# Graph attention in float32: the batch loop written out, x loaded first in each batch, each score issued ahead of its transposes

## The diff under test

All engines: the loop over batches 1 to 6 is written out in the program, so batch numbers are constants, and the semaphore increments behind the `apart` waits are gone. SyncE: the four loads of the next batch's x stand ahead of `spread(b, "q", 1)` instead of behind it. TensorE: in each group, the score of a unit stands ahead of the transposes that it followed, and ahead of their waits. The groups, the work and the buffers are the same.

```diff
-    def wait_for(eng, semaphore, count, apart=False):
-
-        if isinstance(count, int) and count <= 0:
-            return
-        eng.wait_ge(semaphore, count)
-        if apart:
-            eng.sem_inc(wait_passed, 1)
+    def wait_for(eng, semaphore, count):
+
+        if count > 0:
+            eng.wait_ge(semaphore, count)
...
-            def batch(b, first=False, last=False):
-                spread(b, "q", 1)
+            def batch(b, first, last):
                 if not last:
                     for q in range(QUARTERS):
                         load_x(b + 1, q)
+                spread(b, "q", 1)
                 if not first:
                     store_y(b - 1, 1, 0)
...
-                    wait_for(pe, block_taken, U * b + u, apart=True)
+                    score_ahead(u + AHEAD)
+                    wait_for(pe, block_taken, U * b + u)
                     if n > 0 or not first:
                         for what, arg, off in prep_of(n - 1, first, last) if n > 0 else prep_of(GROUPS - 1, False, False):
-                            prep_bank_free(b + off - (n == 0), what, arg, apart=True)
+                            prep_bank_free(b + off - (n == 0), what, arg)
                     transposes(b, u)
-                    score_ahead(u + AHEAD)
-                    wait_for(pe, attn_ready, GROUPS * b + n - 1, apart=True)
+                    score_ahead(u + AHEAD + 1)
+                    wait_for(pe, attn_ready, GROUPS * b + n - 1)
                     transposes(b, u + 1)
-                    score_ahead(u + AHEAD + 1)
-                    wait_for(pe, block_taken, U * b + u + 1, apart=True)
+                    score_ahead(u + AHEAD + 2)
+                    wait_for(pe, block_taken, U * b + u + 1)
                     transposes(b, u + 2)
-                    score_ahead(u + AHEAD + 2)
-                    wait_for(pe, block_taken, U * b + u + 2, apart=True)
+                    score_ahead(u + AHEAD + 3)
+                    wait_for(pe, block_taken, U * b + u + 2)
                     transposes(b, u + 3)
-                    score_ahead(u + AHEAD + 3)
 
                     wait_for(pe, block_taken, U * b + u + 3)
                     for what, arg, off in prep_of(n, first, last):
...
-            batch(0, first=True)
-            with pe.Fori(1, B - 1) as b:
-                batch(b)
-            batch(B - 1, last=True)
+            for b in range(B):
+                batch(b, b == 0, b == B - 1)
```

More of the change, by code:

```diff
@@ L158, in graph_attention @@
         attn_ready = sem("attn_ready")
-        wait_passed = sem("wait_passed")
         def unit(u):
@@ L169, in is_first @@
         def is_first(b, what, arg):
-            return isinstance(b, int) and b == 0 and (what, arg) in FIRST_SPLIT
+            return b == 0 and (what, arg) in FIRST_SPLIT
         def split_for(b, what, arg):
@@ L187, in normalise_x @@
         def normalise_x(eng, b, q):
-            wait_for(eng, rstd_ready, nth(b, "h", q), apart=True)
+            wait_for(eng, rstd_ready, nth(b, "h", q))
             for t in range(2):
@@ L212, in spread @@
             def spread(b, what, arg):
-                wait_for(sp, split_ready, nth(b, what, arg), apart=True)
+                wait_for(sp, split_ready, nth(b, what, arg))
                 back = CU * (arg - 1) if what == "q" else HALVES * CU * (arg[0] - 1)
-                wait_for(sp, scores_ready, U * b + back, apart=True)
+                wait_for(sp, scores_ready, U * b + back)
                 for j in range(HG):
@@ L221, in load_x @@
             def load_x(b, q):
-                wait_for(sp, product["h"], nth(b - 1, "h", q), apart=True)
+                wait_for(sp, product["h"], nth(b - 1, "h", q))
                 sp.dma_start(xh[:, q, :, :], quarter_view(x, b, q)).then_inc(x_loaded[q], DMA)
@@ L227, in load_res @@
                 for p in range(2):
-                    wait_for(sp, y_stored[p], DMA * (2 * b + half), apart=True)
+                    wait_for(sp, y_stored[p], DMA * (2 * b + half))
                     sp.dma_start(res[:, p, :, :], quarter_view(x, b, 2 * half + p)).then_inc(res_loaded[p], DMA)
             def store_y(b, half, p):
-                wait_for(sp, y_ready, nth(b, "o", (half, p)), apart=True)
+                wait_for(sp, y_ready, nth(b, "o", (half, p)))
                 sp.dma_start(quarter_view(out, b, 2 * half + p), res[:, p, :, :]).then_inc(y_stored[p], DMA)
@@ L286, in batch @@
                 load_res(b, 1)
-            batch(0, first=True)
-            with sp.Fori(1, B - 1) as b:
-                batch(b)
-            batch(B - 1, last=True)
+            for b in range(B):
+                batch(b, b == 0, b == B - 1)
             store_y(B - 1, 1, 0)
@@ L325, in prep_product @@
                     half, pair = arg
-                    if isinstance(b, int) and b == 0:
+                    if b == 0:
                         pe.wait_ge(wo_loaded, DMA)
@@ L336, in prep_product, with prep_bank_free @@
                 mm.then_inc(product["qk" if what in "qk" else what], 1)
-            def prep_bank_free(b, what, arg, apart=False):
+            def prep_bank_free(b, what, arg):
                 free = {"h": h_ready, "q": split_ready, "k": split_ready, "v": v_ready, "o": y_ready}[what]
-                wait_for(pe, free, nth(b, what, arg), apart)
+                wait_for(pe, free, nth(b, what, arg))
             def score(b, u):
@@ L349, in score @@
                         wait_for(pe, spread_done[i], spreads(b, OPERANDS_FOR_CHUNK[u // CU], i))
-                if isinstance(b, int) and b == 0 and u < HG:
+                if b == 0 and u < HG:
                     pe.wait_ge(first_spread[j], 2 * len(FIRST_SPLIT) * DMA)
@@ L365, in transposes @@
                 if j in EARLY:
-                    wait_for(pe, exp_ready, len(EARLY) * (GROUPS * b + u // HG) + EARLY.index(j) + 1, apart=True)
+                    wait_for(pe, exp_ready, len(EARLY) * (GROUPS * b + u // HG) + EARLY.index(j) + 1)
                 else:
-                    wait_for(pe, shifted_ready, len(LATE) * (GROUPS * b + u // HG) + LATE.index(j) + 1, apart=True)
+                    wait_for(pe, shifted_ready, len(LATE) * (GROUPS * b + u // HG) + LATE.index(j) + 1)
                 banks = work[WORK_OF[j]]
@@ L475, in norm_step @@
                 elif step == 2:
-                    wait_for(dve, bn_done, nth(b, "h", q), apart=True)
+                    wait_for(dve, bn_done, nth(b, "h", q))
                     for t in range(2):
@@ L516, in mask_and_min @@
                 dve.wait_ge(mask_ready, half * QT + qt + 1)
-                if isinstance(b, int) and b == 0 and u == RING - len(FIRST_SPLIT):
+                if b == 0 and u == RING - len(FIRST_SPLIT):
                     for done in first_spread:
@@ L522, in mask_and_min @@
                 wait_for(dve, block_ready, 2 * (U * b + u + 1 - RING))
-                wait_for(dve, scores_ready, U * b + u + 1, apart=True)
+                wait_for(dve, scores_ready, U * b + u + 1)
                 slot = u % RING
@@ L669, in shift @@
             def shift(b, u):
-                wait_for(pool, masked_ready, U * b + u + 1, apart=True)
+                wait_for(pool, masked_ready, U * b + u + 1)
                 slot = u % RING
```

## What the kernel has to compute

```python
def _L0_gnn_ref(x, adj, Wq, bq, Wk, bk, Wv, bv, Wo, bo):
    B, N, D, H = (4, 1024, 256, 8)
    HD = D // H
    b, n, d = x.shape
    q = (x @ Wq + bq).reshape(b, n, H, HD)
    k = (x @ Wk + bk).reshape(b, n, H, HD)
    v = (x @ Wv + bv).reshape(b, n, H, HD)
    scores = jnp.einsum('bqhd,bkhd->bhqk', q, k) / jnp.sqrt(jnp.float32(HD))
    scores = scores + (1.0 - adj)[None, None, :, :] * -1000000000.0
    attn = jax.nn.softmax(scores, axis=-1)
    out = jnp.einsum('bhqk,bkhd->bqhd', attn, v).reshape(b, n, d)
    return out @ Wo + bo
h = jnp.maximum(_layernorm(x, axis=-1), 0.0)
x = x + _L0_gnn_ref(h, adj, Wq, bq, Wk, bk, Wv, bv, Wo, bo)
```

## Where the time went without the edit

| | |
|---|---|
| time, median of 3 runs | 1229.72 us (1225.02 to 1231.27) |
| the profiled execution | 1223.83 us, span 1222.0 us |
| mean granted TensorE clock | 0.973 of full speed |
| TensorE matmul busy | 1137.4 us (93%) |
| TensorE weight load busy | 878.8 us (72%) |
| VectorE busy | 885.9 us (72%) |
| ScalarE busy | 867.0 us (71%) |
| GpSimd busy | 1009.1 us (83%) |
| DMA queue, share of 16 engines | 30.6% |

### One profiled run, no edit

One profiled execution on the slowest core, in us unless ns is written; L12 is line 12 of the kernel. 1 busy time (PEld: TensorE's weight loads), 2 busy tenths in 40 slices (PEclk: granted clock), 3 DMA queues, 4 the chain that ended last, 5 costly groups with the idle time before them and its releaser, 6 DMA issues.

```text
span 1222.0 us, 52408 instructions
## 1 busy us (share of the span) xinstructions
PE 1137.4 (93%) x20608; PEld 878.8 (72%) x20608; DVE 885.9 (72%) x1610; ACT 867.0 (71%) x1121; POOL 1009.1 (83%) x1160
## 2 busy tenths in 40 slices
PE   5699998999889998899988999889998899999997
PEld 3477786777767777677766777667786677777876
DVE  4587776877668776687767877678776686777774
ACT  2587876777668786677866787667876678778784
POOL 2599887899678996699876998769987699888897
PEclk9799998999999999999998999999999999999999
DMA  7540503414125141342314323143221333224111
GB/s 223 164 104 22 126 27 104 125 45 105 39 80 131 38 105 38 94 117 55 88 38 111 100 70 73 39 113 97 72 71 54 105 90 76 66 80 106 38 29 54
DMA packets 70375, 101.17 MB, mean 83 GB/s; under 512 B 10496, under 2 KB 36352, under 8 KB 70144
## 3 DMA queue, kind: packets, MB, share of 16 engines
q1 hardware_dynamic: 70144, 97.82, 30.6%
HBM read 22.28 MB, written 8.39 MB: 25 GB/s over the span
## 4 chain that ended last, share of the span: by engine, by line
PE 85%; SPq 4%; issue 4%; DMA 3%; DVE 2%; ACT 1%; DVEq 0%; POOL 0%; ACTq 0%
PE work L373 23%; PE scores L358 22%; PE work L396 16%; PE work L314 10%; PE work L322 5%; PE work L334 4%; SPq L210 4%; PE work L388 3%; DMA xh<-in_x_dram 2%; PE work L307 1%; ACT probs_t L628 1%; DVE split L492 0%; ACT split L609 0%; DMA bk_sb<-in_L_gnn_bk_dram 0%; DVE res L509 0%
## 5 line engine op out<-in xcount | busy, mean ns | idle before, releaser
L525 DVE CUSTOM_DVE_ANT_0 ring<-scores,mask 128x1024 f32<-128x1024 f32 x512 | 604.6, 1220 | 158.3 <-PE scores L358 150.4
L373 PEld LDWEIGHTS work<-ident,ring 64*128 64x128 f32 x8192 | 337.8, 143 | 156.6 <-issue 130.0
L626 ACT COPY probs_t<-work 128x1024 f32<-128x1024 f32 x256 | 259.9, 1015 | 256.5 <-PE work L373 254.2
L373 PE MATMUL work<-ident,ring 64*128 64x64 f32 x8192 | 364.8, 229 | 54.3 <-DVE res L509 28.3
L673 POOL TENSOR_SCALAR ring<-ring,rowmin 128x1024 f32<-128x1024 f32 x256 | 287.4, 1123 | 148.4 <-DVE rowmin L525 136.9
L358 PE MATMUL scores<-k,q 64*128 64x512 f32 x2048 | 386.0, 450 | 14.0 <-DMA k<-ring 8.6
L681 POOL TENSOR_TENSOR pair_sum<-probs_t 128x512 f32<-128x512 f32 x256 | 328.4, 1283 | 0.0
L616 ACT ACTIVATE ring<-ring,rowmin 128x1024 f32<-128x1024 f32 x256 | 291.5, 1140 | 14.3 <-DVE rowmin L525 14.3
L628 ACT ACTIVATE probs_t<-work 128x1024 f32<-128x1024 f32 x256 | 262.7, 1026 | 25.0 <-PE work L373 24.1
L396 PE MATMUL work<-probs_t,v 128*32 128x128 f32 x8192 | 247.4, 273 | 0.0
L396 PEld LDWEIGHTS work<-probs_t,v 128*32 128x32 f32 x8192 | 226.5, 110 | 0.0
(11 more groups left out here) (41 smaller groups left out, 665.5 us busy)
## 6 DMA issues: line engine op xcount, KB each, us to landing
q<-split SPq DMA_DIRECT2D x248, 128.0 KB, 2.7
k<-split SPq DMA_DIRECT2D x240, 128.0 KB, 2.8
xh<-in_x_dram SPq DMA_DIRECT2D x32, 256.0 KB, 3.8
res<-in_x_dram SPq DMA_DIRECT2D x32, 256.0 KB, 2.8
out_dram<-res SPq DMA_DIRECT2D x32, 256.0 KB, 2.1
mask<-in_adj_dram SPq DMA_DIRECT2D x8, 512.0 KB, 7.3
k<-ring SPq DMA_DIRECT2D x16, 128.0 KB, 2.7
q<-ring SPq DMA_DIRECT2D x8, 128.0 KB, 2.7
```

What stands on the lines that cost most here:

```text
L373: mm = pe.transpose(banks[:, r, t * QP:(t + 1) * QP], ring[rows, u % RING, t * P:(t + 1) * P], ident[rows, rows])
L525: dve.tensor_tensor_reduce(ring[:, slot, :], scores[u % 2][:, :], mask[:, half * QT + qt, :], 1.0, 3.4e38, ALU.add, ALU.min, rowmin[:, slo ...
L626: act.copy(dst, work[WORK_OF[j]][:, :, :]).then_inc(block_taken, 1)
```

## Measured

Faster: a run takes 5.8% less time than it did.

The changed kernel took 1157.86 us (1156.26 to 1158.51, 4 runs) against 1230.49 us for the kernel before in the same comparison: ratio 0.9418, 95% interval 0.9392 to 0.9444. It is 5.8% faster, about 72 us. The profiled execution has a span of 1154.2 us and a mean granted clock of 0.994, where the one before had 1222.0 us and 0.973.

A forecast was written before the change was run, and what follows sets the result against it. The prediction took TensorE to bound the kernel where the change acts. From 1229.7 us it took 62 for holes and slow clock, added 4 for the new order and took 2 for increments: about 1169 us, range 1153 to 1190.

The forecast's parts named there:

- the x hole: TensorE's transposes wait for VectorE's output drain because x loads queue behind q copies: 28.3 us in six places, all to go.
- the branch back: At the loop's end TensorE waits 4.01 us before the first transposes; writing the loop out saves 19.7 us.
- all seven places of the 19.7 us: TensorE's waits released by nothing but issue, which the prediction put at the loop's five branches back.
- six x holes: Count from the row of transposes waiting for VectorE's output drain: 28.3 us in six places.
- a low clock behind each hole: Clock at 0.69 and 0.66 for about 5 us, 1.3 us lost each time; eleven stretches, 14 us.
- 2 us to the increments: Dropping the semaphore increments behind the waits may give back 2 us.
- the path to be TensorE's alone: TensorE bounds the kernel, busy 141.2 of 150 us in a middle batch; all 62 us saved lie on its path.
- The order: Scores ahead of transposes cost 4 us, at block waits in seven groups without a product; attend elsewhere loses nothing.
- The rival: Each of 128 groups pays a score's 0.7 us waiting for the third block: 90 us back, near 1258; slower's chance 0.02.
- 62, 4 and 2 us: Holes and slow clock save 62 us, the new order costs 4, dropped increments give back 2.
- the x term: Loading x first removes the 28.3 us of waits for the output drain, plus 1.3 us of slow clock per hole.
- the loop with the increments: Branches back save 19.7 us plus 1.3 us of slow clock each; dropped increments save 2 us.

## Review

### Why the prediction was right in direction and size, and which of its steps missed

The main cause: TensorE, whose program is worked off in order, had two holes in each batch, and both are gone. The larger one came from x being late. With the four loads of x moved ahead of the eight copies of q and nothing else changed, the kernel took 1183.9 us against 1228.7: 44.8 of the 72 us. The second stood at the loop's branch back. Writing out the loop and dropping the semaphore increments together took that kernel to 1150.9 us, 33.0 us more. The new order of scores and transposes gave 7.0 us back, to 1157.9 us.

**Two holes and their sizes.** The prediction read from the waits that the time was lost in two places per batch. That was right, and their price was right too. It gave the x hole 4.7 us of idle time and 1.3 us at a low clock. Batch 1, which has no branch back, went from 145.6 to 139.2 us by x alone: 6.4 us. It gave the branch back 4.0 and 1.3 us; with x early and the loop kept, batches with one took 144.4 us and the batch without 139.2, so 5.3 us. It put all seven places of the 19.7 us down to the branch back, where only the five branches are, with 19.3 us.

**The number of x holes.** The prediction took six x holes from one row, that of the transposes waiting for VectorE's output drain. There were seven: in batch 0 there is no output drain at that place, and the hole showed under other names. TensorE's waits of the kernel before in that stretch (50 to 62 us), and VectorE's:

```profile
PE scores L358 <- DVE rowmin L525: 3.1, 1, 3.1
PE work L373 <- DVE attn_t L534: 1.9, 1, 1.9
...
DVE stats L472 <- DMA xh<-in_x_dram: 5.6, 1, 5.6
```

Counting at VectorE's wait for x, eight with the first load of all, would have given seven. Six holes of 6.0 us make 36; the seven took 44.8.

**The slow clock behind a hole.** The prediction charged 1.3 us for a low clock behind each hole. The low clock was there as read, a mean of 0.69 and 0.66 of full speed over 5 us, the lower level of 1.2 GHz for most of those stretches, after 4 to 5 us in which TensorE had stood still. It vanished with the holes: the granted clock of the middle batches went from 0.98 to 1.00, and TensorE's busy time fell by 15 us. In the kernel with x early and the loop kept, a batch with a hole had 1.0 us more busy time than one without, which for twelve holes makes 12 of the 15 (an estimate). The Trainium skill, page "TensorE: Matmul & The Clock Gate", section "What's actually happening", says that the array's clock is throttled by default and released by activity, with 1.2 GHz in the idle state; the traces here agree.

**The loop and the increments.** The prediction charged the branch back to the loop and gave 2 us to the increments. This step missed, though its sum came near: 26 and 2 predicted, 33 measured. With x early and the loop written out but the increments kept, the kernel took 1169.5 us: the written-out loop by itself gave 14 us and dropping the increments then another 19 (11 and 21 if each run is set against its own runs of the kernel before). An increment stands behind VectorE's wait for a score, ahead of the mask. In the loop the mask began 0.91 us behind the score's start in spite of it; in the written-out program 1.00 with it and 0.89 without. The trace shows why: in the loop one semaphore instruction both waits for the score and increments, and the mask starts 0.15 us behind its start. Written out with increments there are two, the second for the increment, and it is 0.25 us; without increments there is one, and it is 0.13. So writing out the loop while keeping the increments takes away 26 us of holes and lays 0.14 us on each of the 96 groups that were in the loop, some 13 us; dropping the increments then takes 0.14 us off all 128 groups, some 18 us (estimates, beside 14 and 19 measured). Increments on VectorE alone, added to the changed kernel, brought 14.5 us back (1172.3 us; 17 us by the ratios), those on all engines 22.3 (1180.2 us). Where the other 5 to 8 us come from was not traced.

**Why 0.1 us on VectorE reaches TensorE.** The prediction held the path to be TensorE's alone between the holes. It is not. The scores alternate between two banks, so the third score of a group waits for the mask of the first. First score to third is 2.18 to 2.31 us in every kernel, and it is the delay of the mask (0.89 to 1.02 us), the mask itself (1.22) and 0.05 to 0.10 to the score. TensorE looks busy all the while, 97% after the change, since the transposes ahead of that score overlap its wait. The Trainium skill, page "Perfetto Trace Analysis", section "Per-engine timelines", describes that a VectorE instruction is pushed to a wait queue and the sequencer goes on, while an instruction that the sequencer handles alone waits in the sequencer itself. By this a semaphore instruction that waits for the score keeps the mask behind it out of the queue until the wait is over, and a second one adds its own time. The 0.25 us with two of them and 0.13 to 0.15 us with one fit with that; no run here shows the queue itself.

**The order.** 4 us predicted, 7.0 measured (1157.9 against 1150.9 with the old order). The part in the last batch was seen: its groups without a product now wait for the last block with no score between, 1.2 us at the longest where it was 0.5, and the batch is 2.7 us longer. For the groups with a product the prediction had nothing: with one ahead of it, `attend` was to lose nothing. A batch of them takes 139.5 us instead of 138.9, 0.04 us a group; first to third score is 0.02 us longer there, and the weight loads of `attend` wait for the last block in 46 places instead of seven. How much of the 0.04 us is either was not separated. With the new order and x late (1193.0 us) TensorE idled 3.5 us in the x hole looked at and not 4.7, so there the new order helped, but there are no such holes any more. The rival, a full score's 0.7 us in each group, did not come.

In all, 62, 4 and 2 us predicted made 1169; the x term was 9 us short, the loop with the increments 5 us, and the order 3 us the other way. That leaves the measured 1157.9 us 11 us below, inside the range.

### What to carry to other kernels

Look for holes of an in-order engine by batch, and count them at their source (the transfer that is late) and not at the wait where they surface, which has another name in the first batch. In a single DMA queue a load that is free to go should not stand behind a copy that must wait: moving four lines gave 45 us here. An engine at 97% busy may still be paced by another one through a pair of buffers: measure from the use of a bank to its next use, and look in the trace for the small instructions that stand between a wait and the work behind it in that chain.

### What the runs showed of the hardware that was not expected

- A branch back of the loop left TensorE without work for 3.7 to 4.0 us, where the body has 2576 matmuls and as many weight loads. In the trace it is the branch instruction in TensorE's queue that takes this time: 3.68 to 3.91 us at each of the five branches back of the kernel before, and 0.08 us at the end of the loop, where it falls through. On the other four engines, whose bodies are far shorter, the same branches back take 0.05 to 0.07 us. In each of the five, and in the five of the kernel with x early and the loop kept, a transfer of 16 KB on the queue for instructions begins 1.25 to 1.64 us after the branch and takes 0.9 to 1.3 us. That TensorE waits there for the first instructions of the body fits with this, but no run changed the length of the body to show it. The Trainium skill, page "Advanced Engine Details and Errata", section "Control Flow Timing", has about 51 ns for a branch and 108 ns for one with a comparison. The four engines with short bodies stay under these 108 ns, and TensorE takes some forty times as long.
- A semaphore increment behind a wait on VectorE delayed the instruction behind it by 0.10 to 0.12 us in a written-out program, where it was an instruction of its own, and had no such cost in a hardware loop, where the trace has wait and increment in one instruction (0.91 us against 1.00 from the score's start to the mask's).
